# Column one-hots tile by tile, the second layer's weights and normalisation prepared one stage earlier, and gathered tiles' places freed singly, in a four-layer graph network

## The diff under test

- Projection stage: one VectorE operation for the four column one-hots of a round becomes four, one per tile, each with the tile's column of indices (now float32) as its scalar; TensorE waits per tile, not per round. Five of the eight weight tiles of the second layer are loaded into a place that the attention stage finds again, after the tables have landed; the normalisation of blocks 0 to 7 is computed at the end of the stage.
- Attention stage: the general product_phase and its Finish class are written out as one function. Weight tiles 0 to 4 are there already, 5 to 7 are loaded into freed places; the normalisation of blocks 8 and 9 follows later. The 128 sums of stored counts are spread singly between the matmul pairs of blocks 1 to 9, where they went in bunches after each k; their buffers lie in the weights' place.
- Relations stage: the semaphore that counts finished sums counts tiles, not quads; each gather waits for its own place alone.

```diff
@@ up_phase
-        col16, row16 = sb("col16", [P, LS], F16), sb("row16", [P, LS], F16)
+        col, row16 = sb("col", [P, LS]), sb("row16", [P, LS], F16)
+        EARLY = slice(0, 8)
+        stage = keep["stage"] = nc.alloc_sbuf_tensor_at("stage", [P, PRE, D], F32, offset=stage_at)
+                if m == FIRST:
+                    sp.wait_ge(s_tab, 16 * MINE)
+                    sp.wait_ge(s_tab_g, 16 * (NS - MINE))
+                    for k in range(PRE):
+                        sp.dma_start(stage[:, k, :], a["L1_gnn_W"][k * P:(k + 1) * P, :]).then_inc(s_stage, 16)
...
+            st.part_scalar(act, EARLY, 0)
...
-                nc.vector.tensor_tensor(one_c[:, m % NR, :, :], along16[:, 0:CW].unsqueeze(1).to_broadcast([P, 4, CW]),
-                                        col16[:, cut].unsqueeze(2).to_broadcast([P, 4, CW]), ALU.is_equal).then_inc(s_one, 1)
+                for x in range(4):
+                    nc.vector.tensor_scalar(one_c[:, m % NR, x, :], along16[:, 0:CW], col[:, 4 * m + x:4 * m + x + 1], None, ALU.is_equal).then_inc(s_one, 1)
...
+                if k - 3 == EARLY.stop - 1:
+                    st.part_var(EARLY)
+            st.part_vector(dve, EARLY, 0)
...
-                pe.wait_ge(s_one, m + 1)
                 for x in range(4):
+                    pe.wait_ge(s_one, 4 * m + x + 1)
@@ attention_phase
+        LATE = slice(8, NT)
+        GAPS = 3 * KD
+        S_AT, S_END = 9, (NT - 1) * GAPS - 3
+        sums_at = spread_over(len(SUMS), S_AT, S_END)
...
+            for k in range(PRE, KD):
+                sp.wait_ge(s_wlo, k - PRE + 1)
+                sp.dma_start(stage[:, k - PRE, :], a["L1_gnn_W"][k * P:(k + 1) * P, :]).then_inc(s_w[k - PRE], 16)
+            sp.dma_start(vec[:, :], row_broadcast(a_row, 2 * D)).then_inc(s_vec, 16)
+            sp.wait_ge(s_wlo, KD)
...
             act_h(nc, act, ln, X, st, 0)
+            w_part(0)
+            ln.part_hi(act, 0)
+            for k in range(1, 3):
+                w_part(k)
+            act_h(nc, act, ln, X, st, 1)
+            for k in range(3, KD):
+                w_part(k)
...
+                        for n in range(2):
+                            last = nc.tensor.matmul(ps[4 + 2 * (b % 2) + n][:, :], x_[:, b % 2, k, :], w_[:, k, n * HALF:(n + 1) * HALF], start=first, stop=end)
+                        if b >= 1 and not end:
+                            for g in sums_at.get((b - 1) * GAPS + 3 * k + j, []):
+                                sum_of_tiles(g)
@@ relations_phase
-                    if n >= 2:
-                        pool.wait_ge(s_agg, n - 1)
                     for j in range(QT):
                         slot = (n % 2) * QT + j
+                        if n >= 2:
+                            pool.wait_ge(s_agg, (n - 2) * QT + j + 1)
...
-                    if before >= 0 and j % 2 == 0:
-                        act.wait_ge(s_agg, (before + 1) // QT + 1)
+                    if before >= 0:
+                        act.wait_ge(s_agg, before + 1)
...
-                    last = nc.tensor.matmul(ps[4 + n % 2][:, :], lhs, got[:, (n % 2) * QT + j, :], start=False, stop=(j == QT - 1))
-                last.then_inc(s_agg, 1)
+                    nc.tensor.matmul(ps[4 + n % 2][:, :], lhs, got[:, (n % 2) * QT + j, :], start=False, stop=(j == QT - 1)).then_inc(s_agg, 1)
```

More of the change, by code:

```diff
@@ L45 @@
 CC = EC // 2
+PRE = 5
 REC = 3
@@ L923, in _, with up_phase @@
                     last_.then_inc(s_v, 1)
-def up_phase(nc, a, t, cst, X, ps, keep, st):
+def up_phase(nc, a, t, cst, X, ps, keep, st, stage_at):
     with Phase(nc) as ctx:
@@ L957, in up_phase @@
         MINE = 12
+        EARLY = slice(0, 8)
         assert STEPS[-1] < LQ
+        stage = keep["stage"] = nc.alloc_sbuf_tensor_at("stage", [P, PRE, D], F32, offset=stage_at)
+        st.begin(ctx, "us")
+        s_stage = sem("w_in")
         def step_at(m):
@@ L971, in _ @@
                 sp.dma_start(t["tiles"][4 * m:4 * m + 4, :].rearrange("x (p c) -> p x c", c=CW), pairs[:, m % NR, :, :]).then_inc(s_out[m % NR], 16)
+                if m == FIRST:
[3 more added lines that the diff above has]
+                        sp.dma_start(stage[:, k, :], a["L1_gnn_W"][k * P:(k + 1) * P, :]).then_inc(s_stage, 16)
             for r in range(NR):
                 sp.wait_ge(s_out[r], 16 * len(range(r, LQ, NR)))
+            sp.wait_ge(s_stage, 16 * PRE)
         @block.gpsimd
@@ L1031, in _ @@
                 link(nc.vector.tensor_tensor(quarter[:, :], quarter[:, :], part[:, :], ALU.add))
-            nc.vector.scalar_tensor_tensor(out=col16[:, :], in0=quarter[:, :], scalar=-float(CW), in1=srcf[:, :], op0=ALU.mult, op1=ALU.add)
+            nc.vector.scalar_tensor_tensor(out=col[:, :], in0=quarter[:, :], scalar=-float(CW), in1=srcf[:, :], op0=ALU.mult, op1=ALU.add)
             link(nc.vector.scalar_tensor_tensor(out=row16[:, :], in0=quarter[:, :], scalar=float(SB), in1=dls[:, :], op0=ALU.mult, op1=ALU.add))
@@ L1099, in _, with attention_phase, sb, sem @@
                     up(k - 2)
-def product_phase(nc, a, t, cst, X, ps, st, tag, weight, finish, keep, new_norm=True):
+def attention_phase(nc, a, t, cst, X, ps, st, h1, al, ar, keep, stage_at):
     with Phase(nc) as ctx:
[L1106 to L1111, removed]
-        sel = keep["sel"]
[L1113 to L1119, removed]
+        def sb(name, shape, dt=F32):
+            return ctx.enter_context(nc.sbuf_tensor("a_" + name, shape, dt))
+        def sem(name):
+            return ctx.sem("a_" + name)
+        def placed(name, shape, dt, offset):
+            return nc.alloc_sbuf_tensor_at("a_" + name, shape, dt, offset=stage_at + offset)
+        a_row = a["L1_gnn_a"].rearrange("a n -> (a n)")
+        assert -(-nc.sbuf_base // 32) * 32 == stage_at
+        sb("room", [P, PRE, D])
+        stage = keep["stage"]
+        HN, WIDE = LS // 2, 2 * CW
+        c_in, c_out = placed("c_in", [P, 3, 2, WIDE], F16, 0), placed("c_out", [P, 2, WIDE], F32, 12 * WIDE)
+        ln = LayerNormRelu(ctx, nc, "a1", ps, deep=1)
+        st.begin(ctx, "a1s")
+        w_hi, w_lo = sb("w_hi", [P, KD, D], F32R), sb("w_lo", [P, KD, D], F32R)
+        vec, prod = sb("vec", [P, 2 * D]), sb("prod", [P, D])
+        s_w, s_whi, s_wlo = [sem(f"w_in{k}") for k in range(PRE, KD)], sem("w_hi_out"), sem("w_lo_out")
+        s_vec, s_chain, s_listed, done = sem("vec_in"), sem("v_chain"), sem("listed"), sem("read")
+        s_cin = [sem(f"tiles_in{r}") for r in range(3)]
+        s_sum, s_cev, s_sumout = sem("tiles_summed"), sem("sums_copied"), [sem(f"counts_out{r}") for r in range(2)]
+        LATE = slice(8, NT)
+        sel = keep["sel"]
+        CHUNKS = P // 2
+        SUMS = [(c, j) for c in range(CHUNKS) for j in range(2)]
+        GAPS = 3 * KD
+        S_AT, S_END = 9, (NT - 1) * GAPS - 3
+        def spread_over(n, first, end):
+            at = {}
+            for i in range(n):
+                at.setdefault(first + i * (end - first) // n, []).append(i)
+            return at
+        sums_at = spread_over(len(SUMS), S_AT, S_END)
+        def within(at, b):
+            return [i for g in range((b - 1) * GAPS, b * GAPS) for i in at.get(g, [])] if b >= 1 else []
@@ L1120, in product_phase @@
         block = ctx.enter_context(nc.Block())
-        def groups_of(b):
-            return range(len(GROUPS) * (b - 1) // (NT - 1), len(GROUPS) * b // (NT - 1)) if b >= 1 else range(0)
         @block.sync
         def _(sp):
-            f.sync(sp)
-            w.load(sp)
+            for k in range(PRE, KD):
+                sp.wait_ge(s_wlo, k - PRE + 1)
+                sp.dma_start(stage[:, k - PRE, :], a["L1_gnn_W"][k * P:(k + 1) * P, :]).then_inc(s_w[k - PRE], 16)
+            sp.dma_start(vec[:, :], row_broadcast(a_row, 2 * D)).then_inc(s_vec, 16)
@@ L1132, in _ @@
                     if c >= 3:
-                        sp.wait_ge(s_sum, len(CUTS) * (c - 2))
+                        sp.wait_ge(s_sum, 2 * (c - 2))
                     for x in range(2):
@@ L1138, in _ @@
                     q, d0 = e // 16, 2 * (e % 16)
-                    sp.wait_ge(s_cev, len(CUTS) * (e + 1))
+                    sp.wait_ge(s_cev, 2 * (e + 1))
                     sp.dma_start(t["counts"].rearrange("(s d) n -> s d n", d=SB)[:, d0:d0 + 2, q * CW:(q + 1) * CW],
-                                 c_out[0:NS, e % 2, :].rearrange("s (d n) -> s d n", d=2)).then_inc(s_cout[e % 2], 16)
+                                 c_out[0:NS, e % 2, :].rearrange("s (d n) -> s d n", d=2)).then_inc(s_sumout[e % 2], 16)
@@ L1142, in _, with w_part @@
             for r in range(2):
-                sp.wait_ge(s_cout[r], 16 * (CHUNKS // 2))
+                sp.wait_ge(s_sumout[r], 16 * (CHUNKS // 2))
         @block.gpsimd
         def _(pool):
-            f.gpsimd(pool)
+            list_puts(nc, pool, t, keep, s_listed, range(PUTS_A1))
         @block.scalar
         def _(act):
-            if new_norm:
-                st.scalar(act)
-            f.before_h(act, 0)
```

(94 more changed lines are left out.)

## The program it belongs to

```python
h = relu(layernorm(x)); x = x + L0(h)   # attention over edges, 4 heads of 64, then out @ W_up (256 -> 1024)
h = relu(layernorm(x)); x = x + L1(h)   # see below
h = relu(layernorm(x)); x = x + L2(h)   # 8 relations: per relation the mean over edges of h[src], @ weight[r]; gate
h = relu(layernorm(x)); x = x + L3(h)   # normalised adjacency times (h @ W.T + b)

def L1(x):
    h = x @ W
    e = exp(-leaky_relu((h @ a_l)[src] + (h @ a_r)[dst], 0.1))
    rowsum = segment_sum(e, src)
    return elu(segment_sum(e[:, None] * h[dst], src) / (rowsum[:, None] + EPS))
```

## Baseline

| | us |
|---|---|
| median of 3 runs | 2877.66 (2876.91 to 2885.0) |
| the profiled execution's own time | 2881.51 |
| its span in the profile | 2879.8 |
| PE busy in the span | 2443.8 (85%) |
| DVE busy | 1642.4 (57%) |
| ACT busy | 1027.5 (36%) |
| POOL busy | 1189.4 (41%) |

### Its profile

One profiled execution on the slowest core, in us unless ns is written; L12 is line 12 of the kernel. 1 busy time (PEld: TensorE's weight loads), 2 busy tenths in 40 slices (PEclk: granted clock), 3 DMA queues, 4 the chain that ended last, 5 costly groups with the idle time before them and its releaser, 6 DMA issues. The chain is left out here.

```text
span 2879.8 us, 37090 instructions
## 1 busy us (share of the span) xinstructions
PE 2443.8 (85%) x13188; PEld 1910.7 (66%) x13188; DVE 1642.4 (57%) x2473; ACT 1027.5 (36%) x2038; POOL 1189.4 (41%) x1101
## 2 busy tenths in 40 slices
PE   2574666528689798899999999999999998989999
PEld 2564555404356477677888888888887777778887
DVE  7997999899721388243001144444445776667421
ACT  0332555434444553412112243344344444432310
POOL 0686777420272386000777534333334655500000
PEclk8687888759899899899999999999999999999999
DMA  3003555443454322342322355555555666555123
GB/s 103 1 28 89 148 147 148 84 112 101 133 135 142 97 70 64 141 155 85 100 78 83 111 179 171 167 172 165 168 164 160 185 193 184 182 201 205 34 88 130
DMA packets 203725, 367.24 MB, mean 128 GB/s; under 512 B 40347, under 2 KB 101522, under 8 KB 203414
## 3 DMA queue, kind: packets, MB, share of 16 engines
q1 hardware_dynamic: 147392, 223.46, 23.2%
q0 software_dynamic: 55072, 138.94, 18.0%
q10 hardware_dynamic: 1078, 2.47, 0.4%
HBM read 267.06 MB, written 96.18 MB: 126 GB/s over the span
## 5 line engine op out<-in xcount | busy, mean ns | idle before, releaser
L1915 PE MATMUL bank<-r_w_hi,r_hT_hi 128*128 128x512 f32 x1600 | 635.7, 397 | 11.2 <-DVE r_w_lo L1743 5.6
L1917 PE MATMUL bank<-r_w_hi,r_hT_lo 128*128 128x512 f32 x1600 | 627.1, 392 | 0.0
L1916 PE MATMUL bank<-r_w_lo,r_hT_hi 128*128 128x512 f32 x1600 | 627.0, 392 | 0.0
L1658 POOL DMA_INDIRECT r_got<-t_y,r_meta x392 | 399.3, 1018 | 481.8 <-PE bank L1885 333.9
L1787 DVE SCALAR_TENSOR_TENSOR r_got<-r_got,r_weigh,r_g_hi 128x512 fp32r<-128x512 f32 x392 | 277.4, 749 | 253.7 <-ACT r_g_hi L1693 252.7
L1915 PEld LDWEIGHTS bank<-r_w_hi,r_hT_hi 128*128 128x128 f32 x1600 | 303.0, 189 | 83.6 <-issue 12.6
L1917 PEld LDWEIGHTS bank<-r_w_hi,r_hT_lo 128*128 128x128 f32 x1600 | 302.8, 189 | 64.9
L1916 PEld LDWEIGHTS bank<-r_w_lo,r_hT_hi 128*128 128x128 f32 x1600 | 303.1, 189 | 60.6
L1296 POOL DMA_INDIRECT t_list<-rec,cell x160 | 216.8, 1355 | 283.7 <-issue 189.8
L1743 DVE TENSOR_TENSOR r_w_lo<-r_stage,r_w_hi 128x512 fp32r<-128x512 f32 x160 | 108.2, 692 | 393.0 <-ACT r_w_hi L1676 392.5
L1693 ACT ACTIVATE r_g_hi<-r_got,r_weigh 128x512 fp32r<-128x512 f32 x392 | 267.5, 719 | 181.3 <-DMA r_got<-t_y,r_meta 139.5
(11 more groups left out here) (397 smaller groups left out, 4377.6 us busy)
## 6 DMA issues: line engine op xcount, KB each, us to landing
t_y<-r_y SPq DMA_DIRECT2D x160, 256.0 KB, 2.3
r_stage<-in_L_gnn_weight_dram SPq DMA_DIRECT2D x128, 256.0 KB
t_tiles<-u_pairs SPq DMA_DIRECT2D x52, 320.0 KB, 2.5
a_c_in<-t_tiles SPq DMA_DIRECT2D x128, 130.0 KB
m_xrq<-t_xr SPq DMA_DIRECT2D x208, 64.0 KB
t_x<-x SPq DMA_DIRECT2D x20, 512.0 KB
t_counts<-a_c_out SPq DMA_DIRECT2D x64, 100.0 KB
q_p<-t_counts SPq DMA_DIRECT2D x10, 640.0 KB
```

The source lines that it names most:

```text
L1658: pool.indirect_dma_start(out=got[:, slot, :].bitcast(F32), out_offset=None, in_=t[f"y{f}"][:, :], in_offset=bass.IndirectOffsetOnAxis(ap= ...
L1915: nc.tensor.matmul(ps[s % 4][:, :], hT_hi[:, k, rows], w_hi[:, k, :], start=(k == 0), stop=False)
L1916: nc.tensor.matmul(ps[s % 4][:, :], hT_hi[:, k, rows], w_lo[:, k, :], start=False, stop=False)
L1917: last = nc.tensor.matmul(ps[s % 4][:, :], hT_lo[:, k, rows], w_hi[:, k, :], start=False, stop=(k == KD - 1))
```

## Timing with the edit

Run time went down by 0.74%.

The changed kernel takes 2859.84 us (median of 9 runs, 2855.46 to 2871.44) against 2884.64 us before (9 runs on the same chips). The ratio is 0.9926, 95% interval 0.9907 to 0.9946: about 21 us faster (0.0074 x 2884.64), where 40 us were forecast, with a range of 2816 to 2858 us. The profiled execution took 2867.83 us, its span is 2866.0 us. It is one of the longer of its nine: the two profiled executions are only 13.7 us apart (2881.51 and 2867.83 us), so marks taken from the two traces add up to some 14 us and not to 21.

What follows compares the result with a forecast made beforehand. The prediction took VectorE to pace projection counting and TensorE to be nearly full in the relations stage. Savings 25 + 6 + 3 + 7 = 41 us, less a little for draining stores, gave 2838 us from 2878, range 2816 to 2858 us.

Steps and rivals of the forecast that it cites:

- the large term: Projection stage: 25 us less, the largest of the four savings, from column one-hots made tile by tile.
- Projection stage, forecast 25 us less: Projection stage: faster one-hots save 21 to 36 us of VectorE time; ScalarE's copies and output DMA leave 25 us.
- the cap: Projection stage: TensorE's 39.4 us of idle time before counting matmuls limits what faster one-hots can save.
- the single pace: Projection stage: VectorE paces the counting; a round's column one-hot takes 1484 ns and TensorE waits for it.
- Start of the attention stage, forecast 6 us less: Attention stage: with five weight tiles loaded and eight blocks normalised, first product some 3 us sooner, no load waits: 6 us.
- Sums spread singly, forecast 3 us less: Attention stage: placing the sums singly between products may save 3 us of small waits.
- The small waits: Attention stage: waits that spreading the sums singly may save, 3 us.
- strongest way to the other side: Small one-hots cost VectorE as much as the large; 128 single sums cost TensorE 0.2 us each: about 2891 us; slower 0.03.
- Relations stage, forecast 7 us less: Relations stage: freeing gathered tiles singly lets gathers start sooner, taking 7 us of TensorE's 18.0 us of waits.
- a cap of 18.0 us: Relations stage: TensorE, nearly full, waits for gathered tiles only 18.0 us between 1780 and 2520 us.

## Looking back

### Why the prediction was wrong

The direction was right and the size was not: 40 us were forecast, about 21 us measured (ratio 0.9926, 0.9907 to 0.9946). The sum had the large term in the wrong stage, left out one cost of the change (the burst of early weight loads) and gave another the wrong sign (sums spread singly). Some 7 us of the distance between 2838 and 2859.84 us are the base: the forecast started from 2878 us, the median of three executions, and nine gave 2884.64 us. The main cause of the measured gain is that GpSimd starts each gather of the relations stage as soon as its own place is free, not when all four places of a set are: with the edits to that stage alone the kernel takes 26.8 us less than before (ratio 0.9907), and with GpSimd's wait alone, ScalarE's left as it was, 21.6 us less (0.9925). The rest of the change together takes some of the 26.8 us back.

- **Projection stage, forecast 25 us less.** The forecast said that VectorE paces the 52 rounds of counting and that the 39.4 us of TensorE's idle time before counting matmuls are what can be had. The cost of the new operation was right (295 ns for a forecast of 305). The failed step is the cap, and the single pace behind it: it added idle time over the whole stage. One wait of it, 13.57 us before the matmul at 648.53 us, ends only after the tables have landed and VectorE has normalised them and split W_up, which the change does not touch: what VectorE gained in the rounds before, it waited for the tables (8.74 us for 4.72), and that matmul came 1.1 us sooner. In the same rounds stores hold ScalarE for part of the time. From 660 to 740 us TensorE was busy 72.19 of 80 us with ScalarE's copies in the gaps, so there was little to take. With the tile-by-tile one-hots alone VectorE did 59.75 us of work there for 73.56, one step still took 10.1 us (10.0 before), and the stage ended 3.9 us sooner. That kernel's whole time fell by 9.8 us (0.9966), of which some 6 us lie in later stages, are of the size of the scatter between traces of the same code, and stay unexplained.
- **The early weight loads, not priced in the forecast.** Five loads of 512 KB, issued at once on the queue that also carries the stores of counts, held ScalarE 6.91 us and TensorE 7.05 us, and TensorE's granted clock (its share of full speed) was then 0.54 in the stretch of 660 to 680 us, near its lower level of 1.2 GHz, where it had been 1.00. So the stage ended 7.2 us later than before (774.40 against 767.15 us). With the five loads issued one at a time it ended at 759.3 us, with the clock at 1.00, and the kernel took 11 us less than the changed one (0.9887 against 0.9926).
- **Start of the attention stage, forecast 6 us less.** The mechanism held, with about twice the size: from the last copy of the stage before to block 0's copy took 25.6 us for 36.7. The forecast expected the first product 3 us sooner, and it came 3.7 us sooner; the larger part, 7.4 us, lies behind it, where TensorE's waits for split weights (6.6 us in four pieces before) are gone. No run isolates this part.
- **Sums spread singly, forecast 3 us less.** The sign was wrong. A lone sum costs TensorE about 0.58 us with the slower matmul pairs beside it, a sum in a bunch of two 0.43 us; the blocks took 15.9 us more, of which 4.3 us in one step that waited for the late normalisation. The small waits that the forecast wanted to save were indeed saved, 6.7 us of TensorE's waits before sums, but an estimate from the two prices, 128 x 0.15 - 6.7 = 12.5 us more, is near the 11.6 us that the other steps took. With the sums back in bunches, and the late normalisation as it is in the changed kernel, the blocks took 169.1 us for 185.4, the long step went too, and the kernel took 17.6 us less (0.9865 against 0.9926). The forecast had this cost as its strongest way to the other side, 0.2 us for each of 128 sums, and gave it too little weight: the trace of before already had the pairs next to sums at 0.54 and 0.58 us apart, for 0.46.
- **Relations stage, forecast 7 us less under a cap of 18.0 us.** The stage shrank by 26.7 us in the traces (1351.0 to 1324.3 us). The failed step is that the idle time of matmuls was taken for all that TensorE lost to gathers. In the late stretch (from the last copied result of the relations to the stage's last product, 344 us before) TensorE's weight loads waited 37.4 us for the split tiles, and after the change 19.7 us; of the 20 us that the stretch shrank, 10.2 us had been counted as busy time of nearly the same number of matmuls (1341 and 1337). By the granted clock, which dipped in 61 us of this stretch before (to 0.91 and 0.84) and in 40 us after (to 0.96), some 5 us of these are an estimate for the clock. The rest stays open: matmul ends are modelled in this profile, so a matmul that is held up may be drawn as a long one, which no run tests.

The terms from runs and traces, -26.8 (gathers) - 3.9 (one-hots) - 11.1 (start of attention) + 15.9 (lone sums) + 11 (burst of loads), sum to -15 us. That is what the two traces show (-13.7 us by their executions' times); all nine executions give -21. The burst of loads is the term that is known least: the same burst, in a kernel with the sums in bunches, let the projection stage end at 766.3 us and not at 774.4 us.

### What to carry to other kernels

Read what an engine lost from the stretch's length and its number of matmuls, or from the rows of weight loads too, before a wait row is used as a cap; and split idle time by stretch before it is put down to one pace. Free buffers of a gather one by one: here that alone was worth 21.6 us. A burst of loads on the queue that carries a stage's stores is paid by whoever waits for those stores: issue the loads one by one (11 us here). Keep small matmuls of another shape together instead of placing them singly between large ones (17.6 us here).

### What the runs showed of the hardware

- Four scalar comparisons of 128x320 f16 on VectorE took 0.93 us in a row (295 ns each, overlapping), one comparison of 128x1280 f16 with broadcast operands 1484 ns. The Trainium skill, "VectorE: DVE Perf Modes", section "The perf-mode tier table (the rule you actually need)", puts `tensor_scalar` on bf16 data in SBUF in a faster mode than `tensor_tensor`. This trace, with f16 data, agrees in the order, by a factor of 1.6 for a round (1.484 / 0.93).
- A sum of two matmuls 104x320 alone between pairs of 128x512 matmuls lengthened TensorE's stream by 0.58 us, in a bunch of two by 0.43 us a sum, with no wait shown in the rows of the matmuls.
- A pair of K=128 matmuls of 128x512 took 1.22 us at the lower level of the clock and 0.73 us at the higher; the slow pair of the changed kernel came about 3 us after a wait of 7.05 us had ended.
